# A decoder layer's last residual addition: on GpSimd instead of VectorE

**Trace summary.** How to read it: one execution, slowest core, us unless ns; L and a number is a source line. 1 busy time by engine, 2 the same in 40 slices (tenths; PEclk the granted TensorE clock), 3 DMA queues, 4 the chain that set the end, 5 groups by cost and what they waited for, 6 DMA issues and landing times.

```text
span 1135.3 us, 22589 instructions
## 1 busy us (share of the span) xinstructions
PE 990.8 (87%) x6273; PEld 745.6 (66%) x6273; DVE 934.1 (82%) x3109; ACT 764.4 (67%) x1638; POOL 597.4 (53%) x702
## 2 busy tenths in 40 slices
PE   4887798888859999972789999999999988999997
PEld 3665576766637888861457667766776666777775
DVE  4997799888747888867779999999999767888885
ACT  2665687767537777841467777778778657777775
POOL 2221478787724444446457887888785353223220
PEclk9999799999969999985689999999999999999999
DMA  3446622323368888833112221222121000000000
GB/s 95 135 133 144 149 89 82 93 84 92 107 195 275 275 280 279 286 119 55 27 31 39 39 40 36 39 39 40 37 38 24 1 1 10 28 21 19 20 29 29
DMA packets 129715, 100.91 MB, mean 89 GB/s; under 512 B 64600, under 2 KB 107392, under 8 KB 129616
## 3 DMA queue, kind: packets, MB, share of 16 engines
q1 hardware_dynamic: 115664, 57.31, 19.1%
q0 software_dynamic: 13952, 42.42, 12.8%
HBM read 43.57 MB, written 30.56 MB: 65 GB/s over the span
## 4 chain that ended last, share of the span: by engine, by line
PE 24%; DVE 13%; POOL 8%; ACT 5%; issue 4%; DMA 1%; ACTq 0%; DVEq 0%; POOLq 0%
PE c_psS L2273 3%; PE c_psS L2272 3%; PE c_psS L2271 3%; POOL c_yr L2543 3%; POOL c_ln_rstd L313 2%; PE c_bA L2164 2%; ACT c_n L322 2%; PE c_psS L2092 2%; DVE c_ln_stats L296 2%; PE c_bC L2164 1%; DVE c_mx L2728 1%; PE c_psO L2118 1%; DVE c_sc L2736 1%; PE c_psS L2268 1%; POOL c_o L2570 1%
## 5 line engine op out<-in xcount | busy, mean ns | idle before, releaser
L1417 POOL DMA_INDIRECT routed_rows<-b_xnw,b_slots x128 | 125.2, 978 | 47.2 <-issue 35.8
L2543 POOL DMA_INDIRECT c_yr<-routed_out,homes x128 | 133.2, 1041 | 31.4 <-issue 31.4
L313 POOL TENSOR_TENSOR c_ln_rstd<-c_ln_vareps,half_neg 128x4 f32<-128x4 f32 x64 | 67.7, 1058 | 72.9 <-DVE c_ln_vareps L306 72.5
L1444 POOL TENSOR_TENSOR b_hl<-b_hf,b_hh 128x512 fp32r<-128x512 f32 x40 | 51.6, 1290 | 87.2 <-ACT b_hh L1349 87.2
L322 ACT ACTIVATE c_n<-c_y,c_ln_shift,c_ln_rstd 128x128 f32<-128x128 f32 x192 | 78.9, 488 | 24.7 <-POOL c_ln_shift L315 24.7
L2271 PE MATMUL c_psS<-d_wkh,d_xl 128*128 128x512 f32 x192 | 88.4, 460 | 0.0
L2622 POOL TENSOR_TENSOR lnD_rstd<-lnD_vareps,half_neg 128x4 f32<-128x4 f32 x16 | 16.2, 1014 | 121.3 <-DVE lnD_vareps L306 121.3
L2490 ACT ACTIVATE c_kbd<-c_kbd,d_big,d_hsc 128x512 f32<-128x512 f32 x64 | 52.0, 813 | 38.6 <-DVE d_hsc L2955 38.6
L2272 PE MATMUL c_psS<-d_wkl,d_xh 128*128 128x512 f32 x192 | 76.4, 398 | 0.0
L2273 PE MATMUL c_psS<-d_wkh,d_xh 128*128 128x512 f32 x192 | 76.4, 398 | 0.0
L2174 PE MATMUL c_bA<-c_l2T,c_hT 128*128 128x128 f32 x512 | 62.2, 275 | 0.0
(11 more groups left out here) (396 smaller groups left out, 3256.7 us busy)
## 6 DMA issues: line engine op xcount, KB each, us to landing
b_wc<-b_we POOLq DMA_DIRECT2D x40, 624.0 KB, 4.0
b_xnw<-routed_rows SPq DMA_DIRECT2D x40, 258.0 KB, 3.9
routed_out<-b_yw SPq DMA_DIRECT2D x40, 256.0 KB, 2.5
X<-in_x SPq DMA_DIRECT2D x16, 256.0 KB, 3.1
out_x<-X SPq DMA_DIRECT2D x16, 256.0 KB, 2.3
ctxs<-in_ctx SPq DMA_DIRECT2D x16, 154.0 KB
mski<-in_mask_BxS_if SPq DMA_DIRECT2D x16, 154.0 KB, 4.3
ctxv<-in_ctx SPq DMA_DIRECT2D x16, 154.0 KB
```

The source lines that it names most:

```text
L313: pool.tensor_tensor(rstd_t, vareps, half_neg[:, :], ALU.pow).then_inc(rstd, 1)
L1417: pool.indirect_dma_start(out=xs, out_offset=bass.IndirectOffsetOnAxis(ap=slots[:, c, g * GB + b:g * GB + b + 1], axis=0), in_=xnw[:, g % ...
L2543: pool.indirect_dma_start(out=yr[:, g % 2, c, b, :], out_offset=None, in_=ys, in_offset=bass.IndirectOffsetOnAxis(ap=homes[:, c, g * GB + ...
```

**Old kernel.**

- time, median of 3 runs: 1134.35 us (1134.01 to 1134.84)
- the profiled execution: its own time, its span: 1137.05 us, 1135.3 us
- busy over the span: PE (TensorE), DVE (VectorE), ACT (ScalarE), POOL (GpSimd): 990.8, 934.1, 764.4, 597.4 us
- busy from 720 to 760 us: PE, DVE, ACT, POOL: 39.28, 37.00, 30.08, 32.15 us
- the addition of o3 to X on VectorE: 16 times, 684 ns (median)
- the product and the addition that make o3, on GpSimd: 16 times each, 1276 and 1275 ns (median)

**Computes.**

```python
def _L1_xattn_ref(tgt, memory, ...):
    ...
    x = _ln(tgt + sa, ln1_g, ln1_b)
    ...
    a = jax.nn.softmax(jnp.einsum('bhnd,bhmd->bhnm', qh, kh) / jnp.sqrt(jnp.float32(d)), axis=-1)
    ca = ...
    x = _ln(x + ca, ln2_g, ln2_b)
    ff = jax.nn.relu(x @ lin1_w.T + lin1_b) @ lin2_w.T + lin2_b
    return _ln(x + ff, ln3_g, ln3_b)
...
x = x + jnp.tanh(g_ffn[0]) * _L0_ffn_ref(_layernorm(x, axis=-1), ...)
x = x + jnp.tanh(g_xattn[1]) * _L1_xattn_ref(_layernorm(x, axis=-1), ctx_1024, ...)
x = x + jnp.tanh(g_ffn[1]) * _L1_ffn_ref(_layernorm(x, axis=-1), ...)
```

**Change tried.** GpSimd's `last` has a third operation, which waits for the second, adds o3 to the group's X, and sets `x_ready`. VectorE's `add_x` and its three calls are gone; VectorE's waits for `x_ready` stay where they were.

```diff
@@ GpSimd
                         pool.tensor_tensor(o3[:, :, :], n3[:, :, :], bcast(g3), ALU.mult).then_inc(o3_ready, 1)
                         pool.wait_ge(o3_ready, g + 1)
                         pool.tensor_tensor(o3[:, :, :], o3[:, :, :], bcast(b3), ALU.add).then_inc(o3b_ready, 1)
+                        pool.wait_ge(o3b_ready, g + 1)
+                        xg = X[:, g * GB:(g + 1) * GB, :]
+                        pool.tensor_tensor(xg, xg, o3[:, :, :], ALU.add).then_inc(x_ready, 1)
@@ VectorE
-                    def add_x(g):
-                        v.wait_ge(o3b_ready, g + 1)
-                        xg = X[:, bass.ds(g * GB, GB), :].rearrange("p b d -> p (b d)")
-                        v.tensor_tensor(xg, xg, o3[:, :, :].rearrange("p b d -> p (b d)"), ALU.add).then_inc(x_ready, 1)
...
                             inverses(k - 2, 2)
-                        if on(k - 5):
-                            add_x(k - 5)
                         if on(k - 2):
                             sums(k - 2, 3)
...
                             if later(g, 1) is False and b == 3:
-                                add_x(NG - 1)
                                 v.wait_ge(x_ready, NG)
...
                     moments3(NG - 1)
-                    add_x(NG - 2)
                     over_groups(v, d_group, d_tail)
```

**Predicted.** The prediction took a loop through several engines, with no engine full, to set the decoder's round of about 22.5 us. Eleven delays gave +14.9 us; up to 1.4 us gain and some slack left about +13: 1147 us, range 1138 to 1153.

**After the run.** Change in run time: +1.8%.

| | before | after |
|---|---|---|
| time, median of 4 runs | 1134.31 us (1134.01 to 1134.84) | 1155.66 us (1154.01 to 1158.33) |
| ratio after to before | | 1.0181 (95% interval 1.0167 to 1.0195) |
| span of the profiled execution | 1135.3 us | 1154.5 us |

The account below looks back on a forecast made before the run.

Parts of the forecast that it names:

- VectorE's 0.68 us a group: Decoder stage, VectorE: the removed addition frees 0.68 us per group, which becomes a longer wait for ScalarE's exponentials, not a shorter chain.
- The strongest way to the other side: Decoder stage: VectorE's order is the true limit, so 11 times 0.68 us come off, about 1127 us; chance of faster 0.07.
- 1.35 us in each of eleven rounds: GpSimd, between b3 addition and second norm: operation 1.28 us plus gap 0.07 us, in rounds with gathers, 14.9 us in all.
- the rounds without gathers: Later decoder rounds, with no gathers on GpSimd: their addition to X was expected to be hidden, costing nothing.
- VectorE would gain up to 1.4 us: End of the decoder stage and start of the next: VectorE may gain up to two additions, 1.4 us.
- slack elsewhere in the loop: Elsewhere in the decoder's loop: slack takes off a little more, leaving about +13 us.

**Why the prediction was wrong in size and right in direction.**

**The main cause.** The change put a third operation, 1.27 us and a gap of 0.07 us, into GpSimd's stream ahead of two gathers and the decoder's second norm. That norm stands in the loop through ScalarE, TensorE and VectorE that sets the length of a round, and it was 0.7 us late already. Eight of the eleven rounds with gathers became longer by 1.32 us each. A kernel in which GpSimd made the same sixteen additions ahead of the next round's first norm, in its idle time, took 1136.28 us, as the kernel before (ratio 1.0007, 0.9994 to 1.0020); one in which VectorE kept its addition and GpSimd had a third operation of that shape at this place was slower by 1.26% (0.99 to 1.53).

**Point by point.** The prediction was 1147 us, in a range of 1138 to 1153 us; measured were 1155.66 us.

- That VectorE's 0.68 us a group would not shorten the round: it held. With the addition left out on both engines the kernel took 1135.74 us (ratio 1.0010, 0.9993 to 1.0028), and VectorE waited 0.77 us for the exponentials in the addition's place. The strongest way to the other side, a gain of 0.68 us a round and 1127 us, fell with it.
- That GpSimd's operation would cost 1.35 us in each of eleven rounds, 14.9 us: it held. In a kernel with the same three operations, in which the clock did not fall in any of the eleven rounds (eight transposes of no use were put into TensorE's wait), they were longer by 14.61 us.
- That the rounds without gathers would hide it: it held; those four kept their lengths within 0.01 us.
- That VectorE would gain up to 1.4 us at the end of the stage and the start of the next layer: it missed. From the last product with g3 to the end of the span the kernel before took 198.0 us, and so did the kernel with no addition at all.
- That slack elsewhere in the loop would take a little off, so that 13 us are left: this is the step that failed, and it failed in sign. Slack took off at most 0.3 us (14.9 - 14.61), and a term was missing from the sum: TensorE's clock, which was put at nothing. TensorE's wait for the second norm grew from 0.86 to 2.07 us (one round of each kernel). In the first three rounds of the profiled execution it was followed by a granted clock of 1.2 GHz, and in the second of them lin1's matmuls right behind it, in the same loop, took 1.62 and 1.92 us instead of 1.12 and 1.02. These three rounds were longer by 2.77 us each, 8.32 us together, where 3 x 1.35 = 4.05 us were due: 4.3 us from the clock.

What sets off the fall is only partly known. In the three kernels whose waits there stayed at 1.15 us or less (the kernel before, the addition put off, no addition) it came in none of 33 rounds; in the two with waits of 1.85 to 2.23 us (the kernel after, and VectorE keeping its addition beside GpSimd's third operation) it came in 4 of 22. With the eight transposes in the wait, which left 1.20 to 1.35 us of it, it came in none of 11, and that kernel took 1150.41 us, 1.23% above the kernel before (0.94 to 1.51) instead of 1.81% (1.67 to 1.95). But the kernel in which VectorE kept its addition had no such transposes, one fall in eleven rounds, and took 1149.57 us on the same chip, so what the transposes did to the clock is not shown.

The Trainium skill, in "TensorE: Matmul & The Clock Gate" (Part 1: The HAM clock gate), says that the gate is set by how busy TensorE has been recently and that idleness lets it fall to half. The trace agrees with that in three rounds of eleven: in the second of them the granted clock was 0.50 from 654 to 656 us, behind the wait. The same page of the Trainium skill says that the number of slow matmuls at the start of a kernel varies from run to run. No run here shows that; how many rounds were slow is known for the profiled executions alone. The single executions after the change lay between 1154.01 and 1158.33 us, those before between 1134.01 and 1134.84 us, and on the chip of the experiments those before between 1130.61 and 1138.62 us.

The account of the profiled span, 1154.5 - 1135.3 = 19.2 us: 18.9 us in the eleven rounds (10.6 in eight at full clock, 8.3 in three with the fall), 1.3 us less ahead of them, where nothing was changed, and 1.7 us more behind the last product with g3. The medians differ by 21.35 us, 2.2 us more than the times of the two profiled executions (1156.23 and 1137.05 us): the profiled execution before was 2.7 us above its median, and no trace shows where these lie.

**What stays open.** Why the fall came in the first three rounds and not in the later ones, though the wait ahead of lin1 was 2.07 us in both, and so whether the clock's 4.3 us would come again on another execution. The 1.7 us at the end were tested by no run: that stretch took 198.0 us before, 199.6 us after, 199.2 us where VectorE kept its addition beside GpSimd's third operation, 200.4 us with the transposes, and 198.5 us with the addition put off.

**What to carry to other kernels.**

An engine with idle time is no free place for work: in a fixed order an operation delays all that stands behind it, so ask for the first instruction behind the new place that another engine waits for, and whether it is late already. Here 1.3 us just ahead of a late norm cost 21 us over the kernel, some 15 of them by the delay in eleven rounds, and the same operation ahead of a norm for which the engine had to wait cost nothing that could be measured. Where a delay lengthens TensorE's waits, look at the granted clock behind them too, because the matmuls that follow can take 1.4 to 1.9 times as long, as lin1's did here.

**What the runs showed of the hardware.**

An addition of GpSimd held up an addition of VectorE while it ran. In the kernel that put the addition off into GpSimd's idle time, the addition at the end of the eleventh round had no gathers ahead of it any more, so it met VectorE's addition of the routed rows to X. GpSimd's and VectorE's timelines of that kernel:

```profile
859.29 1.29 POOL L2575 TENSOR_TENSOR X<-X,c_o 128x512 f32<-128x512 f32 x1
```

```profile
859.37 1.76 DVE L2663 TENSOR_TENSOR X<-X,c_yr 128x512 f32<-128x512 f32 x1
861.17 0.69 DVE L2665 TENSOR_TENSOR X<-X,c_yr 128x512 f32<-128x512 f32 x1
```

The first took 1.76 us instead of 0.68, and that round 23.58 us instead of 22.56. The Trainium skill, in "SBUF — State Buffer" (SBUF: two separate sides), says that VectorE and GpSimd share one pair of ports as an exclusive lock, that a VectorE operation with two inputs in SBUF competes for it with a GpSimd operation that reads SBUF, and that whichever starts second blocks. These rows agree: VectorE's operation ended 0.55 us after GpSimd's (861.13 against 860.58 us), a little less than the 0.68 us that it takes alone.
